# Last-turn tables, z transposes, three norm chains and row sums by the accumulator in an attention and mixture-of-experts kernel

**Profile.** The page is one execution under the profiler, slowest core; times in us unless marked ns, Lnnn a source line. Parts: engine busy times, 40 slices in busy tenths (PEclk is TensorE's granted clock), DMA queues, the critical chain, the costliest instruction groups (busy, mean ns, idle before and its releaser), DMA issues. The chain is left out here.

```text
span 1208.9 us, 27610 instructions
## 1 busy us (share of the span) xinstructions
PE 1049.0 (87%) x8003; PEld 915.8 (76%) x8004; DVE 676.7 (56%) x1582; ACT 581.7 (48%) x1417; POOL 623.5 (52%) x871
## 2 busy tenths in 40 slices
PE   0799999999999999999931999999999999999900
PEld 0688788888878888887730899998889999999800
DVE  4455576666667575676733555555545555555562
ACT  2467566665666656666500343434334443434322
POOL 2445667687676868767625234343333434334402
PEclk9999999999999999999965999999999999999955
DMA  9115234342534535234354527236546263622147
GB/s 278 53 53 192 88 127 171 122 157 88 176 137 138 174 89 180 78 132 148 110 199 148 170 36 185 53 63 176 143 133 158 39 165 85 172 58 42 27 148 139
DMA packets 95863, 152.08 MB, mean 126 GB/s; under 512 B 12752, under 2 KB 63312, under 8 KB 95824
## 3 DMA queue, kind: packets, MB, share of 16 engines
q1 hardware_dynamic: 68240, 115.50, 28.6%
q0 software_dynamic: 14448, 21.96, 9.9%
q10 hardware_dynamic: 13136, 14.12, 4.2%
HBM read 86.33 MB, written 65.22 MB: 125 GB/s over the span
## 5 line engine op out<-in xcount | busy, mean ns | idle before, releaser
L588 POOL TENSOR_TENSOR probs<-probs,row_rec 128x512 f32<-128x512 f32 x128 | 132.6, 1043 | 128.5 <-DVE row_rec L796 128.5
L1248 ACT ACTIVATE hid<-hid 128x512 f32<-128x512 f32 x142 | 89.8, 632 | 172.4 <-DVE hid L1311 172.4
L859 DVE TENSOR_REDUCE neg_max<-s_ps 128x4 f32<-128x512 f32 x128 | 82.4, 686 | 157.3 <-PE s_ps L977 157.1
L1369 PE MATMUL yo_ps<-w_hi,hT_hi 128*128 x568 | 165.1, 291 | 2.9 <-issue 1.7
L674 ACT ACTIVATE probs<-s_ps,neg_max 128x128 f32<-128x128 f32 x512 | 147.7, 387 | 38.8 <-DVE neg_max L859 38.8
L1371 PE MATMUL yo_ps<-w_hi,hT_lo 128*128 x568 | 159.5, 281 | 0.0
L1370 PE MATMUL yo_ps<-w_lo,hT_hi 128*128 x568 | 159.2, 280 | 0.0
L200 POOL TENSOR_TENSOR cells<-cells 128x1 f32<-128x1 f32 x194 | 38.0, 196 | 224.0 <-DVE y L1318 98.7
L1243 ACT ACTIVATE hT_hi<-ht_ps 128x512 fp32r<-128x512 f32 x142 | 77.2, 595 | 118.6 <-PE ht_ps L1406 118.6
L1197 POOL DMA_INDIRECT sum_dram<-y,token x71 | 113.2, 1594 | 40.0 <-issue 32.2
L1311 DVE TENSOR_TENSOR hid<-h_ps,b_all 128x512 f32<-128x512 f32 x142 | 98.2, 691 | 60.1 <-PE h_ps L1371 42.6
(11 more groups left out here) (182 smaller groups left out, 2646.9 us busy)
## 6 DMA issues: line engine op xcount, KB each, us to landing
stage<-in_L_ffn_W SPq DMA_DIRECT2D x16, 1024.0 KB, 6.4
w_split<-piece_hi SPq DMA_DIRECT2D x64, 256.0 KB, 2.2
w_split<-piece_lo SPq DMA_DIRECT2D x64, 256.0 KB, 2.4
w_hi<-w_split SPq DMA_DIRECT2D x32, 512.0 KB
w_lo<-w_split SPq DMA_DIRECT2D x32, 512.0 KB
tile<-routed_in ACTq DMA_DIRECT2D x69, 129.0 KB, 2.1
tokens<-in_x SPq DMA_DIRECT2D x8, 512.0 KB, 3.6
x_bo<-in_x SPq DMA_DIRECT2D x8, 512.0 KB, 3.8
```

The source lines that it names most:

```text
L588: pool.tensor_tensor(probs[:, m % 2, a, :, :], probs[:, m % 2, a, :, :], row_rec[:, a, :].unsqueeze(2).to_broadcast([P, GB, P]), ALU.mult) ...
L859: nc.vector.tensor_reduce(neg_max[:, a, :], s_ps[:, a, :, :], AX_X, ALU.max, negate=True).then_inc(maxed, 1)
L1248: nc.scalar.activation(hid[:, 512 * a:512 * a + 512], hid[:, 512 * a:512 * a + 512], ACT.Gelu).then_inc(h_ready, 1)
L1369: mm(out, a_hi, b_hi, start=start, stop=False)
```

**Starting point.**

| what | value |
|---|---|
| time, median of 3 runs | 1212.05 us (1209.43 to 1213.29) |
| profiled execution: its own time | 1210.67 us |
| profiled execution: its span | 1208.9 us |
| PE (TensorE) busy | 1049.0 us, 87% |
| DVE (VectorE) busy | 676.7 us, 56% |
| ACT (ScalarE) busy | 581.7 us, 48% |
| POOL (GpSimd) busy | 623.5 us, 52% |
| PE busy from 40 to 545 us | 494.25 of 505 us |
| PE busy from 590 to 630 us | 22.73 of 40 us |
| PE busy from 1150 to 1209 us | 0.45 of 59 us |

**Task.**

```python
# 32 sequences of 128 tokens; D = 256, context 192, 16 heads of 64, 8 experts, H = 1024, float32
x = x + attention(layernorm(x), ctx, Wq, Wk, Wv, Wo, bo)      # softmax over 128 keys
z = layernorm(x)
logits = z @ Wg + bg;  top2 = top_k(logits, 2);  scores = softmax(top2 values)
y = sum over the two experts e of a token: scores_e * (gelu(z @ W1[e] + b1[e]) @ W2[e] + b2[e])
x = x + (layernorm(z + y) * gamma + beta)
```

**Patch.**

- The exponentials give their row sums by ScalarE's accumulator output; VectorE's sum of them is gone.
- The z transposes of TensorE and their evictions move behind the projections of step 4.
- In the last turn the splits of pieces 3 to 7 are each made one step earlier, and group 6 is scattered whole in step 7. The last group has its own index tile.
- The last group's second rows are normalised by ScalarE, its beta is added by VectorE behind the tables, and its x2 is stored behind SyncE's padding.
- The final norms are taken in chains of 2, 3 and 3 groups in place of two chains of 4.

```diff
-TAIL = NG // 2 * GB
+TAIL = (2, 3, 3)
...
 SPLIT_STEPS = {0: [0], 1: [1], 2: [2], 5: [3], 6: [4, 5], 7: [6, 7]}
+SPLIT_STEPS_LAST = {0: [0], 1: [1], 2: [2], 4: [3], 5: [4, 5], 6: [6, 7]}
...
+ALL_PICKS = [(b, k) for b in range(GB) for k in range(2)]
...  ring_order
-        if gate and m == Z_STEP:
-            order += ["z0", "z1"]
...
             order += [f"q{m}", f"k{m}", f"v{m}"]
+        if gate and m == Z_STEP:
+            order += ["z0", "z1"]
...
+        def places_of(g):
+            return places_last if is_last(g) else places
...  SyncE
             store_z(NG - 1)
+            pad(sp, 0, E // 2)
             store_x2(NG - 1)
-            pad(sp, 0, E // 2)
...  GpSimd
-                        scatter(g - 1 if isinstance(g, int) else pool.snap(g - 1), SCATTER_STEPS[m])
+                        scatter(g - 1 if isinstance(g, int) else pool.snap(g - 1), ALL_PICKS if is_last(g) else SCATTER_STEPS[m])
...
-                    for n in SPLIT_STEPS.get(m, ()):
+                    for n in (SPLIT_STEPS_LAST if is_last(g) else SPLIT_STEPS).get(m, ()):
                         split(g, n)
...
-            for m in range(RANK_STEP):
-                if m in SCATTER_STEPS:
-                    scatter(NG - 2, SCATTER_STEPS[m])
-            pool.wait_ge(norm_ready, NG + 2)
-            second_rows(NG - 1)
-            add_beta(NG - 1)
-            scatter(NG - 1, [(b, k) for b in range(GB) for k in range(2)])
+            number(NG - 1)
+            pool.wait_ge(second_ready, 1)
+            pool.wait_ge(z_ready, NG)
+            scatter(NG - 1, ALL_PICKS)
...  ScalarE
-                    last = nc.scalar.activation(probs[:, m % 2, a, b, :], s_ps[:, a, b, :], ACT.Exp, bias=neg_max[:, a, b:b + 1])
+                    last = nc.scalar.activation(probs[:, m % 2, a, b, :], s_ps[:, a, b, :], ACT.Exp, bias=neg_max[:, a, b:b + 1],
+                                                accum_out=row_sum[:, a, b:b + 1])
...
-                    if m == Z_STEP and not is_first(g):
-                        routed_tokens_out(g)
                     if m == CX_STEP and not is_first(g):
                         routing_odds(g)
                     if not (is_last(g) and m >= CX_STEP):
                         projected(g, m)
+                    if m == Z_STEP and not is_first(g):
+                        routed_tokens_out(g)
...
+            act.wait_ge(norm_ready, NG + 2)
+            for b in range(GB):
+                last = nc.scalar.activation(z_last[:, b, 1, 0:D], x2[:, b, :], ACT.Identity,
+                                            scale=rstd[:, GB + b:GB + b + 1], bias=shift[:, GB + b:GB + b + 1])
+            last.then_inc(second_ready, 1)
...  VectorE
-                link(nc.vector.tensor_reduce(row_sum[:, a, :], probs[:, m % 2, a, :, :], AX_X, ALU.add))
                 nc.vector.reciprocal(row_rec[:, a, :], row_sum[:, a, :]).then_inc(rec_ready, 1)
...
-                if not is_first(last):
+                if not is_first(last) and not is_last(last):
                     dve.wait_ge(scattered, (16 * 2 * GB) * last)
-                nc.vector.tensor_copy(places[:, :, :], place_f[:, :, :]).then_inc(places_ready, 1)
+                nc.vector.tensor_copy(places_of(last)[:, :, :], place_f[:, :, :]).then_inc(places_ready, 1)
...
+            dve.wait_ge(second_ready, 1)
+            nc.vector.tensor_tensor(x2[:, :, :], x2[:, :, :], beta_all[:, :].unsqueeze(1).to_broadcast([P, GB, D]),
+                                    ALU.add).then_inc(beta_added, 1)
...  TensorE
-                    if m == Z_STEP and not is_first(g):
-                        transpose_routed(g)
...
                         project(g, m)
+                    if m == Z_STEP and not is_first(g):
+                        transpose_routed(g)
...  the experts' tail, VectorE
             scale(0)
             scale(1)
-            for g in range(NG):
+            for g in range(TAIL[0]):
+                finish(g)
+            scale(2)
+            for g in range(TAIL[0], NG):
                 finish(g)
```

More of the change, by code:

```diff
@@ L51 @@
 CONSTS = 10
-TAIL = NG // 2 * GB
+TAIL = (2, 3, 3)
+TAIL_TILES = max(TAIL) * GB
+assert sum(TAIL) == NG
 TILE_BITS = 7
@@ L306, in attention @@
         place_f = sb("place_f", [P, GB, 2])
-        places = sb("places", [P, GB, 2], U32)
+        places, places_last = sb("places", [P, GB, 2], U32), sb("places_last", [P, GB, 2], U32)
         gap, odds, p_best = sb("gap", [P, GB]), sb("odds", [P, GB]), sb("p_best", [P, GB, 2])
@@ L340, in attention @@
         x2_stored, z_stored, scattered = sem("x2_stored"), sem("z_stored"), sem("scattered")
+        second_ready = sem("second_ready")
         numbered, tables_ready = sem("numbered"), sem("tables_ready")
@@ L581, in scatter @@
                     pool.indirect_dma_start(
-                        out=routed_in, out_offset=bass.IndirectOffsetOnAxis(ap=places[:, b, k:k + 1], axis=0),
+                        out=routed_in, out_offset=bass.IndirectOffsetOnAxis(ap=places_of(g)[:, b, k:k + 1], axis=0),
                         in_=z_of(g)[:, b, k, :], in_offset=None).then_inc(scattered, 16)
@@ L1112, in _ @@
             mm(n_ps, ones_b[:, :], chosen_sum[:, :], start=True, stop=True).then_inc(counted, 1)
-LINKS_PER_GROUP = 47
+LINKS_PER_GROUP = 31
 def experts(nc, routed_in, ident, cells, weights, tables, tile, tile_in, sum_dram, gamma, out):
@@ L1140, in experts @@
         gamma_all = sb("gamma_all", [P, D])
-        stats, mv = sb("stats2", [P, TAIL, 6]), sb("mv2", [P, TAIL, 2])
-        tmp = sb("tmp2", [P, 2 * TAIL])
-        rstd, shift = sb("rstd", [P, 2, TAIL]), sb("shift", [P, 2, TAIL])
+        stats, mv = sb("stats2", [P, TAIL_TILES, 6]), sb("mv2", [P, TAIL_TILES, 2])
+        tmp = sb("tmp2", [P, 2 * TAIL_TILES])
+        rstd, shift = sb("rstd", [P, NG * GB]), sb("shift", [P, NG * GB])
         h_ps, ht_ps = psum("h_ps", [P, 2, 512]), psum("ht_ps", [P, 2, 4, P])
@@ L1281, in _ @@
             high_hidden(SLOTS - 1)
[L1283 to L1289, removed]
+            for g in range(NG):
+                act.wait_ge(norm_ready, [n for n in range(len(TAIL)) if sum(TAIL[:n]) <= g][-1] + 1)
+                for b in range(GB):
+                    one, at = sum_all[:, g, b, :], g * GB + b
+                    n = nc.scalar.activation(one, one, ACT.Identity, scale=rstd[:, at:at + 1], bias=shift[:, at:at + 1])
+                n.then_inc(normed, 1)
         @block.vector
@@ L1342, in scale @@
             def scale(i):
-                for n in range(NG // 2):
-                    dve.wait_ge(sum_in[i * (NG // 2) + n], 16)
+                first, count = sum(TAIL[:i]), TAIL[i]
+                for n in range(count):
+                    dve.wait_ge(sum_in[first + n], 16)
                     for b in range(GB):
-                        last = nc.vector.bn_stats(stats[:, n * GB + b, :], sum_all[:, i * (NG // 2) + n, b, :])
+                        last = nc.vector.bn_stats(stats[:, n * GB + b, :], sum_all[:, first + n, b, :])
                 link(last)
-                for b in range(TAIL):
+                for b in range(count * GB):
                     last = nc.vector.bn_aggr(mv[:, b, :], stats[:, b, :])
                 link(last)
-                rsqrt_and_shift(nc, link, mv, tmp, rstd[:, i, :], shift[:, i, :]).then_inc(norm_ready, 1)
+                at = slice(first * GB, (first + count) * GB)
+                rsqrt_and_shift(nc, link, mv[:, 0:count * GB, :], tmp, rstd[:, at], shift[:, at]).then_inc(norm_ready, 1)
                 dve.wait_ge(norm_ready, i + 1)
```

**Effect.** The kernel now needs 0.67% more time.

The changed kernel takes 1218.7 us (median; 1217.7 to 1220.9) against 1212.05 us before (1208.34 to 1213.29), five runs of each: 1.0067 times as long by the means of the runs, 95% interval 1.0052 to 1.0081 (the two medians alone give 1.0055). The profiled execution took 1218.51 us, its span 1216.7 us, 7.8 us more than the span before.

What follows compares the result with a forecast made beforehand. TensorE was taken to bound the attention up to about 590 us, then the last scaling, held by the split of piece 6. Sum: 1212 + 9.4 - 1.5, so 1219 to 1220 us, stated as 1219; range 1203 to 1227.

Steps and rivals of the forecast that it cites:

- the load would take as long as before: Last turn: SyncE still stores piece 4 only behind the first expert's load, so GpSimd splits piece 6 at about 618 us.
- the load would start 8.5 us earlier: Last turn: the first expert's load still waits for step 5's projections, so it starts 8.5 us earlier and no more.
- the last scaling would end at about 624 us: End of attention: splits 6 and 7 stand ahead of the last scaling, which ends at about 624 us where it was 603.
- From there to the indices' values: End of attention: 24.7 us from the last scaling to the last indices' values, as before, so these come at about 649.
- the last group's own indices: End of attention: own last indices remove the wait until 639.70, but that gain is already spent by then.
- From them to the tile load: Indices to first tile load: 15.9 us as before, filled by eight scatters, tables, added beta and the store of x2.
- the first tile load: Start of the experts: the first tile load moves to about 665 us, 9.4 us later.
- The tail: Tail: first output leaves about 6 us earlier, the other six wait for the third norm chain; 1.5 us gained.
- the row sums would cost nothing on either engine: Attention: row sums leave VectorE and cost ScalarE something, neither is the limit there; counted as nothing.
- The z transposes: Attention: moving them behind the projections removes most of TensorE's 9.0 us of waits for z, say 8.5 us.
- The strongest way to the other side: Piece 6's split does not hold the last scaling; z, indices (12 us) and tail pay: about 1192 us; faster overall 0.14.

**Why the prediction was right.**

The main cause of the slower time is the new order of splits in the last turn (a turn is the work on one of the eight groups of sequences, in eight steps). GpSimd waits 29.2 us for the store of weight piece 4, which SyncE issues only behind the load of the first expert's weights, and that wait now stands ahead of the last scaling of probabilities, so TensorE waits 27.9 us for them. With the old order of splits put back in the changed kernel, and nothing else, it took 1191.2 us where the kernel before, timed again beside it, took 1208.5 (0.9856, 0.9839 to 0.9872); with the new order as its only change the kernel before took 1225.5 us (1.0142, 1.0125 to 1.0158); and with the new order kept but pieces 4 and 5 stored ahead of the load the changed kernel took 1189.4 us (0.9838, 0.9818 to 0.9857). The last run shows that the wait and not GpSimd's work is the price, and that it lies in SyncE's order.

The forecast was 1219 us, slower (its terms add up to 1219.9), and the time is 1218.7 us. The mechanism was the forecast one; that the number came out so close is partly luck, as the points show:

- That the load would take as long as before held: 29.6 us from its start to the store of piece 4, as against 29.45 before. In the program SyncE waits for each transfer of the load before it issues the next, and the trace has 25.8 of the 29.6 us as SyncE's waits for these transfers. The Trainium skill states in "DMA: Bandwidth & Descriptors", section "Anatomy of one DMA — SWDGE (gpsimd) path", that DMA engines do not wait on semaphores: "any semaphore wait happens on the issuing sequencer before dispatch". The trace agrees: the store of piece 4 is issued at 611.97 us, behind these waits, though GpSimd had ended that split at 581.95.
- That the load would start 8.5 us earlier "and no more", because it waits for the projections of step 5 as before, missed in a detail: it starts 9.16 us earlier. In the kernel before SyncE waited for the split of piece 3, stored it at 590.50 and issued the load at 591.51, with no wait for the projections; in the changed kernel that split comes a step earlier and SyncE then waits 0.3 us for them. SyncE's last store of x2 (the rows after the attention) ahead of the load moved by 8.5 us; the rest is the earlier split, which by itself moved the load from 591.51 to 590.68.
- That the last scaling would end at about 624 us held: 623.8.
- From there to the indices' values (to the end of the instruction that forms them) the forecast took 24.7 us over from the kernel before; it was 26.55. The busy time by stretch shows where (stretch, its length, busy time of TensorE, its weight loads, VectorE, ScalarE, GpSimd, granted clock, share of the DMA engines, GB/s): first the kernel before, from the end of the scaling to the sum into x2 and from there to the indices' values; then the changed kernel, its wait and the same two stretches (these end where the instruction with the values starts, 0.22 us ahead of the ends above).

```profile
603.02:609.41 6.39, 6.20 (x56) 5.67 (x56) 2.12 (x8) 1.54 (x3) 2.01 (x3) 1.00 0.63 180
609.41:627.48 18.07, 5.93 (x33) 5.38 (x33) 10.56 (x57) 1.40 (x3) 0.64 (x2) 0.56 0.55 184
```

```profile
594.90:622.80 27.90, 0.00 (x0) 0.00 (x0) 0.69 (x1) 0.60 (x1) 4.76 (x6) 0.55 0.52 172
623.76:632.13 8.37, 8.23 (x57) 7.57 (x56) 0.69 (x1) 1.79 (x3) 6.39 (x7) 0.73 0.29 103
632.13:650.09 17.96, 5.92 (x33) 5.38 (x33) 10.44 (x58) 3.48 (x7) 1.65 (x3) 0.58 0.13 46
```

  The first stretch took 6.39 us at a granted clock of 1.00 (2.4 GHz), and 8.37 us at a mean of 0.73 after: it comes behind 27.9 us without a matmul, in which the mean granted clock was 0.55, near the lower of its two levels (1.2 GHz). The second is as long as before.
- That the last group's own indices, without the wait of 12.0 us for earlier scatters, would only win back a part held: the indices follow their values at once. From them to the tile load 15.9 us were forecast and 14.7 measured. Together the first tile load moved by 9.45 us, where 9.4 were forecast; the 1.9 us too few in the stretch before and the 1.2 us too many here nearly cancel.
- The tail was 2.6 us shorter where 1.5 were counted, between two single executions. Kernels with the old tail took 51.0 to 53.4 us for it and kernels with the new one 50.7 to 52.2, and none had the new tail alone, so what it is worth is not shown.

One step missed outright: that the row sums would cost nothing on either engine. With the row sums moved to ScalarE's accumulator output, and nothing else, the kernel before took 1214.7 us where it took 1210.7 without (1.0043, 1.0026 to 1.0059), and its load started 3.8 us later. The trace shows a second ScalarE instruction, of 220 ns, behind each exponential; the exponentials then start about 0.35 us apart in place of about 0.25. ScalarE is not the limit on average, at 51% of the span, but in step 6 the eviction of the next group's tokens stands behind four exponentials. There TensorE starts its projections 0.25 us later in the turn around 446 us, and in five turns the weight load of that projection waits 0.16 to 0.18 us for the tokens, which it does in no kernel without the accumulator. A turn, counted from one store of x2 to the next over the six turns before the load, took 71.5 us before, 71.9 us with the accumulator alone, 70.0 us with the z transposes moved alone and 70.3 us in the changed kernel. With the accumulator alone that is 2.2 of the 3.8 us; the other 1.5 us lie ahead of the first of these stores (159.61 us before, 161.13 with the accumulator alone). Most of them are waits of weight loads in the first turn for ScalarE's eviction of transposed probabilities: 1.28 and 0.39 us near 58 and 65 us, where the kernel before has one of 0.57 us. The Trainium skill states in "ScalarE: Activation LUTs", section "What ACT_TABLE_LOAD costs", that an ACTIVATE with a pointer as bias takes about 280 ns and 0.833 ns for each element; an estimate by that for 128 elements is 387 ns, and the trace agrees: the exponentials of the kernel before took 387 ns.

This miss was hidden by others in the opposite sense. The z transposes were counted at 8.5 us and are worth 10.8 us by themselves: moved behind the projections as the only change, they brought the kernel from 1210.7 to 1199.9 us (0.9910, 0.9891 to 0.9928) and the load 10.4 us forward. The list of the matmuls' waits showed 9.0 us for z; that of the weight loads' has 10.6. At the load, 10.4 us from the transposes and 0.8 from the earlier split of piece 3, less 2.4 for the accumulator (579.98 us in the changed kernel with the sums back on VectorE, 582.35 with the accumulator), make 8.8 of the 9.16 measured. That this is close to the 8.5 forecast is luck: no term of it was forecast at its size. With the 3.8 us that the accumulator cost as the only change the sum would be 7.4, and each of these figures is from one execution.

The strongest way to the other side was priced at about 1192 us, 20 us less than before, with the condition that the split of piece 6 would not hold the last scaling, for instance because the weights arrive much sooner. The condition did not come about, since the load is no shorter for being earlier; the price was nearly right, as the two kernels without the hold show: with the old order of splits and with pieces 4 and 5 stored first the changed kernel took 17.3 and 19.1 us less than the kernel before.

**What to carry to other kernels.**

A wait that costs nothing where it stands becomes a cost as soon as critical work is queued behind it on the same engine: before work is moved earlier on an engine, look at what ends its waits, and follow that back through the queue of the engine that releases it. If the releaser is itself queued behind something long, reorder there first: two pieces stored earlier in SyncE's queue turned 0.7% slower into 1.6% faster. And an engine at half of its span is not free in each step: a few tenths of a microsecond in front of an eviction that the busiest engine needs come back in every turn, and they may show only in the waits of the weight loads.

**What the runs showed of the hardware.**

The accumulator output of an exponential is read by an instruction of its own. The view of ScalarE's groups by shape, 100 to 520 us, in the changed kernel (count, busy us and mean ns, idle before):

```profile
L682 ACT ACTIVATE probs<-s_ps,neg_max 128x128 f32<-128x128 f32 x384 | 136.5, 380 | 29.8 <-DVE neg_max L872 29.8
L682 ACT ACTIVATION_READ_ACCUMULATOR probs<-s_ps,neg_max 128x1 f32 x384 | 84.3, 220 | 0.0
```

The 220 ns overlap with the exponentials on both sides, so a group of four takes 0.36 us longer (1.38 for 1.02) and not 0.88. On VectorE the sum that it replaces was one instruction of 685 ns for the same four; there TensorE's projections did not wait for it.

TensorE was slow after it had stood still: the granted clock was 1.00 in the last steps of the attention (586.7 to 592.8 us), 0.55 in the 27.9 us of waiting and 0.73 in the 8.37 us behind it. In the kernel before, without such a wait ahead of them, the same matmuls took 6.39 us at a granted clock of 1.00, so this cost 2 us on top of the wait. The first twelve matmuls into y_ps behind the wait start 0.21 us apart, those from 629 us on 0.12 us, as in the kernel before.
